# Linear attention scores taken in f32 from phiQ and V, in row tiles on four banks

## The chip, the cores and the metric

The kernel runs on the eight cores of one Trainium2 chip. Each core works on its own 4 of the 32 sequences and there is no traffic between cores, so the time of an execution is that of the slowest core, in device microseconds (us). Five engines of a core appear below: PE (TensorE, matmuls; PEld is its weight loading), DVE (VectorE), ACT (ScalarE), POOL (GpSimd) and SP (SyncE, which only issues transfers here). Each runs its own instruction list in order; they meet at semaphores. Less time is better.

## The reference

Two layers work on x (32 sequences x 128 tokens x 128 features) with a context of the same shape. Every sublayer begins with a layer norm and ends in a gated addition.

- Layer 0: causal softmax attention (16 heads of 8) from x to the context, then a mixture of 20 experts with the best two weighted.
- Layer 1: causal *linear* attention, then a three-layer product with weights of +1 and -1 (128 to 512 to 512 to 128).

The change is in the linear attention. Its reference, cut down:

```
phi(x) = elu(x) + 1                       # min(exp(x),1) for x<0, x+1 above
q, k = phi(x Wq + bq), phi(ctx Wk + bk);  v = ctx Wv + bv        # heads of 8
S_t = S_{t-1} + k_t outer v_t ;  Z_t = Z_{t-1} + k_t
out_t[j] = (sum_d q_t[d] S_t[j][d]) / (q_t[j] Z_t[j] + 1e-6)
```

In its head the carried state contracts the query with the *value* index: out_t[j] is the sum over tokens s up to t of k_s[j] * (v_s . q_t). So the "scores" of a head are V times phi(q), 128 x 128 per head and sequence, masked to s <= t and then multiplied by the keys.

## The kernel before

A core's 4 sequences form two halves of two. The order of work on each engine is a hand-written list of calls at the end of each engine's function; nothing is scheduled by a planner. All weights and activations stay in SBUF; eight banks of PSUM (M0, M1, S0 to S3, P0, P1, each 128 x 512 f32) are passed from stage to stage.

Layer 0's attention splits queries and keys into f16 high and low parts. `stack` on SP copies them by transfers so that one head's four parts (8 rows each) fill 32 partitions: a K=32 matmul then gives an almost f32 score. The linear attention of layer 1 does the same with V and phi(q):

- V1 comes early: PE writes P0, ACT writes the high part twice (`values1_high`), DVE the low part (L644 to L646) between the maxima of layer 0's attention, SP stacks it into Vst by four transfers of 32 KB.
- After layer 1's norm, per half h: PE transposes xn (L936) and multiplies by Wq (L1108); DVE takes min(q,0) (L769), ACT exp (L337), DVE max (L773) to give phiQ; ACT writes the high part of phiQ (L230 by L340), DVE the low part (L778), SP stacks both (L189). `denominators` on POOL (L547, L548) and `reciprocals` on DVE (L783) prepare the division.
- `linear_scores(b, pair)` on PE (L1121): for a sequence b and two of the four places, 8 f16 matmuls of K=32 into two banks, one of which DVE copies to SBUF with the mask (L790) and the other ACT (L354), which POOL then masks (L530). `weigh_keys(b)` (L1135) multiplies the masked scores of a sequence by the keys, 16 f32 matmuls in four column tiles.
- On DVE the division (L795), on PE the projection (L1046), on DVE the addition and the next norm (L801, L605 to L616), for half 0 and later for half 1.

Earlier, at the seam of layer 0's attention and mixture, DVE runs `mixture_input_low` (L685), `mlp_outer_weights` (L808 to L811, which prepare the weights of the last sublayer), the reciprocal and division of half 1 (L670, L671), the gate and then the mixture additions (L746). POOL at that time finishes the causal masks (L493) and `experts_low` (L499) and then waits for the next variance, which it raises to -1/2 in `inverse_deviation` (L455).

`keep_clock(n)` (L1104) issues n matmuls of 512 columns whose result nobody reads.

## Time and profile before

| | us |
|---|---|
| median of the two runs | 123.13 (122.61 to 123.64) |
| the profiled execution | 123.24 |
| its span on the slowest core (core 1) | 121.5 |
| spans of the other cores | 118.3 to 120.8 |
| busy on core 1: PE / DVE / ACT / POOL | 94.8 / 82.3 / 57.8 / 50.1 |
| 49 matmuls of `keep_clock` among PE's | 13.1 |
| mean granted TensorE clock, core 1 / core 4 | 0.911 / 1.000 |

The profiled execution's time is 1.74 us longer than its span: what lies before the first and behind the last instruction. No engine is busy throughout; the chain of work that ended last runs through PE for 43% of the span, DVE for 30%, ACT for 8% and POOL for 2%.

### The profile page before, as it was taken

How to read it: one execution, taken by the hardware profiler on the slowest of the kernel's cores; microseconds unless marked ns; L12 is line 12 of the kernel's file. 1: busy time of each engine (PE TensorE's matmuls, PEld its weight loads, DVE VectorE, ACT ScalarE, POOL GpSimd, SP SyncE). 2: the span in 40 equal slices, each digit the busy share in tenths (PEclk: the TensorE clock that was granted, in tenths of full speed). 3: DMA queues.
4: the chain of work that ended last, by engine and by line, in shares of the span. 5: the costliest groups of instructions: out<-in, count | busy, mean ns of one | idle time of the engine just before them, and what ended most of it. 6: DMA issues, size and time to landing. Idle time of an engine off the chain costs nothing.

```text
span 121.5 us, 2586 instructions; the slowest of 8 cores (118.3 to 121.5 us)
## 1 busy us (share of the span) xinstructions
PE 94.8 (78%) x973; PEld 55.7 (46%) x973; DVE 82.3 (68%) x219; ACT 57.8 (48%) x132; POOL 50.1 (41%) x104
## 2 busy tenths in 40 slices
PE   0197969999979785952789999929989886898981
PEld 0155527356656564530243334304443553695960
DVE  4447364577445944999979566998777978947541
ACT  2332754357898433901969187511226933513330
POOL 7209874048828229102015729560607914420000
PEclk9999955999999999999755699996799999999998
DMA  3799973001600000000000000000020300000011
GB/s 81 169 232 301 333 191 86 0 5 38 142 0 5 3 0 5 0 0 0 0 0 0 0 5 0 0 0 3 22 65 3 87 2 0 5 0 0 12 36 43
DMA packets 5960, 5.71 MB, mean 47 GB/s; under 512 B 828, under 2 KB 5564, under 8 KB 5820
## 3 DMA queue, kind: packets, MB, share of 16 engines
q1 hardware_dynamic: 5516, 4.87, 15.3%
q10 hardware_dynamic: 432, 0.67, 1.7%
q8 instruction: 8, 0.13, 0.4%
q14 instruction: 4, 0.03, 0.1%
HBM read 3.18 MB, written 0.26 MB: 28 GB/s over the span
## 4 chain that ended last, share of the span: by engine, by line
PE 43%; DVE 30%; issue 8%; ACT 8%; DMA 5%; POOL 2%; SPq 1%; DVEq 0%; POOLq 0%
PE M L1104 5%; DVE xn L616 5%; PE S L985 3%; PE P L1135 3%; DVE X L746 3%; PE S L1166 3%; DMA Qst<-QS 3%; DVE rden L670 3%; DVE rowmax L662 3%; PE S L1066 2%; POOL rstd L455 2%; DMA X<-in_x 2%; PE S L989 2%; DVE stats L605 2%; PE S L1068 2%
## 5 line engine op out<-in xcount | busy, mean ns | idle before, releaser
L455 POOL TENSOR_TENSOR rstd<-veps,halfneg 128x2 f32<-128x2 f32 x8 | 5.7, 713 | 29.5 <-DVE veps L611 29.5
L662 DVE TENSOR_REDUCE rowmax<-S 128x4 f32<-128x512 f32 x16 | 10.3, 686 | 9.5 <-PE S L989 9.5
L331 ACT ACTIVATE MIX<-S,gates 128x128 f32<-128x128 f32 x40 | 11.0, 374 | 7.5 <-DVE gates L724 3.8
L493 POOL TENSOR_SCALAR_AFFINE_SELECT EX<-EX 128x512 f32<-128x512 f32 x16 | 9.7, 636 | 9.4 <-ACT EX L300 9.4
L1104 PE MATMUL M<-WH,XH 128*128 128x512 f16 x49 | 13.1, 421 | 0.0
L746 DVE SCALAR_TENSOR_TENSOR X<-S,gates,X 128x128 f32<-128x128 f32 x28 | 9.3, 346 | 3.6 <-PE S L1068 3.3
L616 DVE TENSOR_SCALAR xn<-X,mv,rstd 128x128 f32<-128x128 f32 x16 | 8.8, 680 | 4.1 <-POOL rstd L455 4.1
L300 ACT ACTIVATE EX<-S 128x512 f32<-128x512 f32 x16 | 8.7, 595 | 5.5 <-PE S L1019 5.5
L516 POOL TENSOR_TENSOR MIX<-MIX 128x512 f32<-128x512 f32 x5 | 6.3, 1265 | 11.3 <-ACT MIX L331 11.2
L1066 PE MATMUL S<-WH,XH 128*128 128x512 f16 x17 | 7.4, 436 | 1.1 <-DVE X L746 0.9
L1104 PEld LDWEIGHTS M<-WH,XH 128*128 128x128 f16 x49 | 5.0, 107 | 6.7 <-issue 2.5
L1067 PE MATMUL S<-WL,XH 128*128 128x512 f16 x17 | 7.5, 439 | 0.0
L1068 PE MATMUL S<-WH,XL 128*128 128x512 f16 x17 | 7.5, 439 | 0.0
L985 PE MATMUL S<-later,idb 128*128 128x512 bf16 x16 | 6.1, 436 | 1.4 <-DMA Qst<-QS 1.2
L1038 PE MATMUL P<-EX,Vpad 128*32 128x128 f32 x128 | 6.6, 278 | 0.0
L922 PE MATMUL M<-ctxT,WA 128*128 128x256 f32 x4 | 2.3, 668 | 5.5 <-DMA WA<-in_wa 5.5
L1038 PE MATMUL P<-EX,OnesPad 128*32 128x128 f32 x128 | 6.4, 273 | 0.0
L936 PE MATMUL M<-idf,xn 128*128 128x128 f32 x12 | 2.4, 284 | 4.9 <-DVE xn L616 4.9
L499 POOL TENSOR_TENSOR WL<-We,WH 128x512 f16<-128x512 f32 x5 | 5.8, 1158 | 0.3 <-ACT WH L288 0.3
L530 POOL TENSOR_SCALAR_AFFINE_SELECT EX<-EX 128x512 f32<-128x512 f32 x8 | 4.9, 634 | 1.9 <-ACT EX L354 1.8
L1019 PE MATMUL S<-mT,sel 128*128 128x128 f16 x64 | 5.0, 220 | 0.8 <-ACT mT L292 0.7
L354 ACT COPY EX<-S 128x512 f32<-128x512 f32 x8 | 4.4, 587 | 2.4 <-PE S L1121 2.4
(212 smaller groups left out, 222.5 us busy)
## 6 DMA issues: line engine op xcount, KB each, us to landing
We<-in_We SPq DMA_DIRECT2D x1, 1280.0 KB, 10.2
Qst<-QS SPq DMA_DIRECT2D x16, 64.0 KB, 2.1
Kst<-KS SPq DMA_DIRECT2D x8, 64.0 KB, 4.4
Vst<-VS SPq DMA_DIRECT2D x4, 128.0 KB, 2.7
kbits<-in_kbits SPq DMA_DIRECT2D x1, 448.0 KB, 11.0
WB<-in_wb ACTq DMA_DIRECT2D x1, 400.0 KB, 6.3
ctxT<-in_ctxT ACTq DMA_DIRECT2D x2, 128.0 KB, 3.7
X<-in_x SPq DMA_DIRECT2D x2, 128.0 KB, 4.2
```

Source lines behind the costliest of these rows:

```text
L300: A.activation(EX[n % (2 * PLACES)][:, :, :].rearrange("s q t -> s (q t)"), AB[i % 2][:, :], ACT.Exp)\
L331: last = A.activation(MIX[SFIRST[h] + k][:, j, e * D:(e + 1) * D], AB[j][:, e * D:(e + 1) * D], ACT.Identity, scale=gates4[:, HB * h + j, ...
L455: g.tensor_tensor(rstd[:, half], veps[:, half], halfneg[:, half], ALU.pow).then_inc(S["ln_rstd"], 1)
L493: g.affine_select(out=ex[:, :, :], in_=ex[:, :, :], compare_op=ALU.is_ge, fill=0.0, base=0, pattern=[[0, QUADS], [1, T]], channel_multipli ...
L616: last = v.tensor_scalar(xn[:, b, :], X[:, b, :], mv[:, b, 0:1], rstd[:, b:b + 1], ALU.subtract, ALU.mult)
L662: vb.later(v.reduce_max(rowmax[:, b, i, :], VB[i % 2][:, :].rearrange("t (q s) -> t q s", q=QUADS), AX.X))
L746: ins = v.scalar_tensor_tensor(X[:, b, :], XP[n % len(XP)][:, e * D:(e + 1) * D], gates4[:, b, x:x + 1], X[:, b, :], ALU.mult, ALU.add)
L985: mm(VB[i % 2][:, :].rearrange("t (q s) -> t q s", q=QUADS), idb[:, :], later[:, :].unsqueeze(1).broadcast_to([T, QUADS, T]), start=True, ...
L1038: last = mm(P[h][quad(q), at:at + T], lhs, EX[n % (2 * PLACES)][:, q, :], start=(j, part, i) == (0, 0, 0), stop=(j, part, i) == (HB - 1, 1 ...
L1066: mm(ps[:, :], XH[:, cols(b)], high, start=True, stop=False)
L1068: return mm(ps[:, :], XL[:, cols(b)], high, start=False, stop=True)
L1104: mm(M0[:, :], XH[:, cols(0)], WH[:, 0:EQ, :].rearrange("d e n -> d (e n)"), start=True, stop=True)
```

## The change

- The scores of the linear attention are taken straight from f32 data. ACT writes V1 once, in f32 (`V1T`). POOL makes four copies of it (`Vz`), copy i with all rows zeroed but those 8 of each 32-row group that belong to place i; the 0/1 columns come with the table `sel32`, which gets four more columns.
- `linear_scores(b)` on PE is one call per sequence: 16 f32 matmuls of K=32, four row groups q on four banks (S0, S2, S1, S3), for each of the four places. It waits until all four banks of the sequence before are free. The bank now holds one row group with its four places, where before it held one place with its four row groups; `weigh_keys` indexes accordingly.
- Gone are the high and low parts of V1 and of layer 1's phiQ (two ACT, one of them resized; three DVE instructions), the 12 transfers that stacked them, a memset, and the factor 32 in the denominators.
- The lists are written in another order: PE takes the scores of sequence 0 before the transposes of half 1, with 8 and 8 `keep_clock` matmuls where 20, 8, 5 and 8 stood; ACT and DVE copy sequence 0's scores before they go on with half 1; on POOL `residual1` and the masks of sequence 0 come before `denominators(1)`.

```diff
@@ sb @@
-        QS, KS, VS = (sb(n, [D, TYPES, W], F16) for n in ("QS", "KS", "VS"))
-        Qst, Kst, Vst = (sb(n, [128, QUADS, W], F16) for n in ("Qst", "Kst", "Vst"))
+        QS, KS = (sb(n, [D, TYPES, W], F16) for n in ("QS", "KS"))
+        Qst, Kst = (sb(n, [128, QUADS, W], F16) for n in ("Qst", "Kst"))
+        V1T = sb("V1T", [D, W]); Vz = sb("Vz", [D, PLACES, W])
@@ SP @@
-            sp.wait_ge(S["v1_hi"], 1)
-            sp.wait_ge(S["v1_lo"], 1)
-            stack(Vst, VS, slice(0, W), "v_stacked")
-            for h in range(HALVES):
-                sp.wait_ge(S["q1_hi"], h + 1)
-                sp.wait_ge(S["q1_lo"], h + 1)
-                stack(Qst, QS, hcols(h), f"q1_stacked{h}")
@@ ACT @@
-                high_twice(VS, slice(0, 2), slice(0, W), P0[:, :], func=ACT.Identity, bias=bv1).then_inc(S["v1_hi"], 1)
+                A.activation(V1T[:, :], P0[:, :], ACT.Identity, bias=bv1).then_inc(S["v1_ready"], 1)
...
             turned(2, 0, M0)
             queries1_exp(0)
-            queries1_high(0)
+            linear_scores(0, 0)
+            linear_scores(0, 1)
             turned(2, 1, M0)
             queries1_exp(1)
-            queries1_high(1)
-            linear_scores(0, 0)
-            linear_scores(0, 1)
             linear_scores(1, 0)
@@ POOL @@
+            def values1_placed():
+
+                pool.wait_ge(S["v1_ready"], 1)
+                for i in range(PLACES):
+                    last = g.tensor_scalar(Vz[:, i, :], V1T[:, :], sel32[:, HEADS + i:HEADS + i + 1], None, ALU.mult)
+                last.then_inc(S["v1_placed"], 1)
...
-                g.tensor_scalar(d, d, EPS_LIN, SCALE1, ALU.add, ALU.mult).then_inc(S["den_ready"], 1)
+                g.tensor_scalar(d, d, EPS_LIN, None, ALU.add).then_inc(S["den_ready"], 1)
...
             experts_low(4)
+            values1_placed()
             inverse_deviation(1, 1)
...
-            for h in range(HALVES):
-                denominators(h)
-            for b in range(HB):
-                for pair in range(2):
-                    linear_masked(b, pair)
+            denominators(0)
+            for pair in range(2):
+                linear_masked(0, pair)
             for h in range(HALVES):
                 residual1(h)
+            denominators(1)
+            for pair in range(2):
+                linear_masked(1, pair)
@@ DVE @@
-            def values1_low():
-                dve.wait_ge(S["v1_hi"], 1)
-                v.scalar_tensor_tensor(VS[:, 2, :], P0[:, :], bv1, VS[:, 0, :], ALU.add, ALU.subtract).then_inc(S["v1_lo"], 1)
...
-            def queries1_low(h):
-                dve.wait_ge(S["q1_hi"], h + 1)
-                v.scalar_tensor_tensor(QS[:, 1, hcols(h)], phiQ[:, hcols(h)], SCALE1, QS[:, 0, hcols(h)], ALU.mult, ALU.subtract)\
-                    .then_inc(S["q1_lo"], 1)
...
@@ PE @@
-            def linear_scores(b, pair):
-
-                n = 2 * b + pair
-                if b % HB == 0 and pair == 0:
-                    pe.wait_ge(S[f"q1_stacked{b // HB}"], 16 * QUADS)
-                if n == 0:
-                    pe.wait_ge(S["v_stacked"], 16 * QUADS)
-                pe.wait_ge(S["vb_free"], LINV + max(n - 1, 0))
-                pe.wait_ge(S["ab_free"], LINA + n - 1)
-                for q in range(QUADS):
-                    for i, ps, done in ((2 * pair, VB[pair], "linv_ps"), (2 * pair + 1, AB[pair], "lina_ps")):
-                        last = mm(ps[:, cols(q)], Vst[quad(i), q, cols(b)], Qst[quad(i), q, cols(b)],
-                                  start=q == 0, stop=q == QUADS - 1, tile_position=(QROWS * i, 0))
-                        if q == QUADS - 1:
+            def linear_scores(b):
+
+                if b % HB == 0:
+                    pe.wait_ge(S["q1_phi"], b // HB + 1)
+                if b == 0:
+                    pe.wait_ge(S["v1_placed"], 1)
+                pe.wait_ge(S["vb_free"], LINV + 2 * b)
+                pe.wait_ge(S["ab_free"], LINA + 2 * b)
+                for i in range(PLACES):
+                    for q, ps, done in ((0, VB[0], "linv_ps"), (1, AB[0], "lina_ps"), (2, VB[1], "linv_ps"), (3, AB[1], "lina_ps")):
+                        last = mm(ps[:, cols(i)], Vz[quad(q), i, cols(b)], phiQ[quad(q), cols(b)], start=True, stop=True,
+                                  tile_position=(QROWS * q, 0))
+                        if i == PLACES - 1:
                             last.then_inc(S[done], 1)
...
-                        last = mm(P[h][quad(q), cols(j)], Kpad[:, b, q, i, :], EX[PLACES * (b % 2) + i][:, q, :],
+                        last = mm(P[h][quad(q), cols(j)], Kpad[:, b, q, i, :], EX[QUADS * (b % 2) + q][:, i, :],
```

The line numbers of the changed kernel are lower by 3 to 20 than those before. POOL's list behind the last `experts_low`, before (L499 `experts_low`, L455 `inverse_deviation`, L516 the first fold of the mixture):

```order
L499 TENSOR_TENSOR WL<-We,WH 128x512
L455 TENSOR_TENSOR rstd<-veps,halfneg 128x2
L516 TENSOR_TENSOR MIX<-MIX 128x2x256
```

and of the change:

```order
L487 TENSOR_TENSOR WL<-We,WH 128x512
L518 TENSOR_SCALAR Vz<-V1T,sel 128x512 x4
L443 TENSOR_TENSOR rstd<-veps,halfneg 128x2
L504 TENSOR_TENSOR MIX<-MIX 128x2x256
```

Four instructions over 128 x 512 f32 stand where POOL went on to wait for the variance.

DVE's list from the norm of half 1 to the division of half 0, before (L616 normalise, L783 reciprocals, L769 and L773 phiQ, L778 its low part, L790 the copies of the scores, L795 the division):

```order
L611 TENSOR_SCALAR veps<-mv 128x2
L778 SCALAR_TENSOR_TENSOR QS<-phiQ,QS 128x256
L616 TENSOR_SCALAR xn<-X,mv,rstd 128x128 x2
L783 RECIPROCAL rden<-rden 128x256
L769 TENSOR_SCALAR qmin<-P,WA 128x256
L773 SCALAR_TENSOR_TENSOR phiQ<-P,colq,qmin 128x256
L778 SCALAR_TENSOR_TENSOR QS<-phiQ,QS 128x256
L790 TENSOR_TENSOR EX<-S,triT 128x512 x4
L783 RECIPROCAL rden<-rden 128x256
L795 TENSOR_TENSOR On<-P,rden 128x256
```

and of the change:

```order
L608 TENSOR_SCALAR veps<-mv 128x2
L613 TENSOR_SCALAR xn<-X,mv,rstd 128x128 x2
L778 TENSOR_TENSOR EX<-S,triT 128x512 x2
L771 RECIPROCAL rden<-rden 128x256
L762 TENSOR_SCALAR qmin<-P,WA 128x256
L766 SCALAR_TENSOR_TENSOR phiQ<-P,colq,qmin 128x256
L778 TENSOR_TENSOR EX<-S,triT 128x512 x2
L771 RECIPROCAL rden<-rden 128x256
L783 TENSOR_TENSOR On<-P,rden 128x256
```

Two copies of scores and the first reciprocal now stand between the norm of half 1 and the queries of half 1.

PE's list from the queries of half 0, before (L1104 `keep_clock`, L936 transposes, L1108 queries, L1121 scores, L1135 `weigh_keys`, L1046 projection):

```order
L1108 MATMUL P<-xnT,WB 128x256
L1104 MATMUL M<-WH,XH 128x512 x20
L936 MATMUL M<-idf,xn 128x128 x2
L1108 MATMUL P<-xnT,WB 128x256
L1104 MATMUL M<-WH,XH 128x512 x8
L1121 MATMUL S<-Qst,Vst 128x128 x16
L1104 MATMUL M<-WH,XH 128x512 x5
L1121 MATMUL S<-Qst,Vst 128x128 x16
L1135 MATMUL P<-EX,Kpad 32x128 x32
L1046 MATMUL M<-WB,On 128x128 x2
L1121 MATMUL S<-Qst,Vst 128x128 x16
L1104 MATMUL M<-WH,XH 128x512 x8
```

and of the change:

```order
L1093 MATMUL P<-xnT,WB 128x256
L1089 MATMUL M<-WH,XH 128x512 x8
L1105 MATMUL S<-phiQ,Vz 128x128 x16
L921 MATMUL M<-idf,xn 128x128 x2
L1093 MATMUL P<-xnT,WB 128x256
L1105 MATMUL S<-phiQ,Vz 128x128 x16
L1119 MATMUL P<-EX,Kpad 32x128 x32
L1031 MATMUL M<-WB,On 128x128 x2
L1105 MATMUL S<-phiQ,Vz 128x128 x16
L1089 MATMUL M<-WH,XH 128x512 x8
```

25 of the `keep_clock` matmuls between the queries of half 0 and the keys' weighing are gone, and the scores of sequence 0 have moved ahead of the transposes.

## Rows read from the trace of the kernel before

**Rows 1.** All cores: span and mean granted TensorE clock of each.
```profile
core 1: 121.5 us, clock 0.911
...
core 4: 119.7 us, clock 1.000
```

**Rows 2.** Chain of waits of core 1: start, duration, what.
```profile
50.81 1.68 DVE rden L670
...
57.04 0.23 DVE gates L724
```

**Rows 3.** Timeline of core 1, POOL and DVE: start, duration, engine, line.
```profile
45.61 2.40 POOL L493 TENSOR_SCALAR_AFFINE_SELECT EX<-EX 128x512 f32<-128x512 f32 x4
45.69 1.23 DVE L616 TENSOR_SCALAR xn<-X,mv,rstd 128x128 f32<-128x128 f32 x2 [0.84 <-POOL rstd L455]
...
57.19 0.60 DVE L616 TENSOR_SCALAR xn<-X,mv,rstd 128x128 f32<-128x128 f32 x2
```

**Rows 4.** The same view: POOL's last experts_low, the DVE instructions beside and behind it.
```profile
47.98 1.16 POOL L499 TENSOR_TENSOR WL<-We,WH 128x512 f16<-128x512 f32 x1
...
48.36 1.06 DVE L685 TENSOR_TENSOR XL<-X2T,XH 128x256 f16<-128x256 f32 x1 [1.45 <-ACT XH L306]
...
49.41 0.41 DVE L809 TENSOR_SCALAR w<-kbits 128x512 f16<-128x512 uint8 x1
49.74 0.68 DVE L810 TENSOR_TENSOR w<-kbits 128x512 f16<-128x512 uint8 x1
50.45 0.35 DVE L811 TENSOR_SCALAR w<-w,sg 128x512 f16<-128x512 f16 x1
...
55.75 0.70 POOL L455 TENSOR_TENSOR rstd<-veps,halfneg 128x2 f32<-128x2 f32 x1 [6.61 <-DVE veps L611]
```

**Rows 5.** Timeline of core 1, early: V1's low part, and the maxima behind it on PE and DVE.
```profile
27.65 0.74 DVE L646 SCALAR_TENSOR_TENSOR VS<-P,WA,VS 128x512 f16<-128x512 f32 x1
...
27.91 0.40 PE L989 MATMUL S<-Kst,Qst 32*128 32x128 f16 x8
...
28.34 1.29 DVE L662 TENSOR_REDUCE rowmax<-S 128x4 f32<-128x512 f32 x2
```

**Rows 6.** Timeline of core 1, linear attention, DVE, POOL and PE.
```profile
86.84 1.24 DVE L616 TENSOR_SCALAR xn<-X,mv,rstd 128x128 f32<-128x128 f32 x2 [0.59 <-POOL rstd L455]
...
88.03 1.75 DVE L783 RECIPROCAL rden<-rden 128x256 f32<-128x256 f32 x1
...
90.25 0.48 DVE L769 TENSOR_SCALAR qmin<-P,WA 128x256 f32<-128x256 f32 x1 [0.46 <-PE P L1108]
...
91.22 0.48 DVE L773 SCALAR_TENSOR_TENSOR phiQ<-P,colq,qmin 128x256 f32<-128x256 f32 x1 [0.48 <-ACT qmin L337]
...
91.78 0.74 POOL L547 TENSOR_TENSOR rden<-phiQ,zT 128x256 f32<-128x256 f32 x1 [3.79 <-DVE phiQ L773]
...
92.74 2.48 DVE L790 TENSOR_TENSOR EX<-S,triT 128x512 f32<-128x512 f32 x4
...
93.16 1.22 POOL L530 TENSOR_SCALAR_AFFINE_SELECT EX<-EX 128x512 f32<-128x512 f32 x2
...
95.93 1.08 PE L1135 MATMUL P<-EX,Kpad 128*32 128x128 f32 x32 [0.37 <-issue]
```

**Rows 7.** The same view, PE: the scores, the projection, the transposes behind the norms.
```profile
81.16 0.44 PE L936 MATMUL M<-idf,xn 128*128 128x128 f32 x2 [1.96 <-DVE xn L616]
...
91.80 0.42 PE L1121 MATMUL S<-Qst,Vst 32*128 32x128 f16 x16
...
97.62 0.71 PE L1046 MATMUL M<-WB,On 128*128 128x128 f32 x4 [0.61 <-DVE On L795]
...
101.89 0.44 PE L936 MATMUL M<-idf,xn 128*128 128x128 f32 x2 [1.12 <-DVE xn L616]
```

**Rows 8.** Core 1 by stretches: length, busy PE, PEld, DVE, ACT, POOL, granted clock, DMA.
```profile
79.00:82.00 3.00, 0.63 (x3) 0.20 (x2) 2.96 (x8) 0.37 (x1) 1.94 (x2) 1.00 0.00 0
82.00:86.00 4.00, 3.94 (x11) 1.66 (x12) 3.39 (x13) 1.05 (x3) 0.00 (x1) 0.61 0.01 2
```

More of the change, by code:

```diff
@@ L1282, in head_rows @@
     head = np.arange(HEADS)
[L1283 removed]
+    row = np.arange(128)[:, None]
+    places = row % QROWS // HD == np.arange(PLACES)
+    return np.concatenate([row == QROWS * (head // QUADS) + head % QUADS, places], axis=1).astype(np.float32)
 def kernel(**inputs):
```

45 lines of the change are left out of this document (16 added, 29 removed).

## The prediction, written before the changed kernel had run

> **What bounds the kernel now.** I read the spans of all cores first [rows 1]: core 1 is the slowest with 121.5 us at a mean clock of 0.911, core 4 never left the high clock and needs 119.7. So the state of TensorE's clock is worth some 2 us between equal programs, and the slowest core sets the time. Then the chain of waits and the timelines, in two places.
>
> At the seam between attention and mixture DVE has no gap: from the low part of the mixture's input through L809 to L811, the reciprocal at 50.81 [rows 2] and the gate at 57.04 one instruction follows the other, and the mixture waits for that gate. POOL has nothing to do in that time: behind `experts_low`, which ends at 49.14, it stands idle for 6.61 us until the variance comes [rows 4].
>
> In the linear attention DVE, POOL and PE hand over to each other: norm of half 1 (ends 88.08), reciprocal of half 0, queries of half 1 at 90.25 and 91.22, their denominators on POOL from 91.78, then POOL's four masks from 93.16 on, then `weigh_keys(1)`, which waits for the last of them, at 95.93 [rows 6]. The stacked copies are ahead of the scores at 91.80 [rows 7], but PE comes there from `keep_clock` without a pause: the transfers are hidden by 28 such matmuls.
>
> **The change, part by part.** The sum is made against the profiled execution, 123.24 us, which is 1.74 above its span and 0.11 above the median of 123.13.
>
> *V1 without its parts.* ACT writes half as many columns, DVE's low part (0.74 us, from 27.65) goes. But DVE's next maxima, at 28.34, read what PE was writing from 27.91 to 28.31 [rows 5], so DVE would have waited for PE there anyway. I count 0, at best -0.3 (if ACT's shorter write brings something forward). The transfers, the memset and the factor 32 cost nobody now: 0.
>
> *Four copies on POOL.* They land in the 6.61 us that POOL is idle, so POOL's own list is not late. One such instruction is not in the trace; the nearest are POOL's masks of 512 columns, four in 2.40 us [rows 3], 0.60 each; the dearer bound is L499, 1.16 for 512 columns with two inputs [rows 4]. So POOL works from 49.14 to about 51.5, at most 53.8.
>
> DVE is then where it has L809, L810 and L811 to do, and POOL and DVE get in each other's way. Two normalising instructions took 0.60 us at 57.19 with POOL idle and 1.23 beside POOL's masks, each ending right behind one mask [rows 3]; L685 began at 48.36 and ended at 49.42, 0.28 behind the end of L499 [rows 4]. So a DVE instruction that meets such a POOL instruction waits for its end, and gets in before the next one. The page "SBUF — State Buffer" of the Trainium skill (its part on the two sides of SBUF) says the same of a port pair that both share: whoever starts first has it for the whole instruction, and on DVE's side it concerns only instructions in a two-port mode or with two SBUF inputs. By that page L809, L810 and L811 each wait out at most one POOL instruction, +1.8, and the reciprocal behind them, which reads PSUM, never waits.
>
> L808 handles one column, and the reciprocal comes when POOL is at its last copy, so three instructions count, each waiting out up to one POOL instruction of 0.60: 1.8 us at most by the cheap price, 3.5 by the dear one, 0 if DVE always gets in first. I take 1.5, since the first wait is partly under way when L809 comes at 49.41. DVE has no slack from there to the gate, so all of it arrives: **+1.5** (0 to +3.5).
>
> *First half of the linear attention.* Without low part and stacking, sequence 0's scores can run at phiQ of half 0, beside the norm of half 1. But DVE now does their two copies and the reciprocal between the norm and the queries of half 1. From 88.08: two copies at 0.62 (four took 2.48) to 89.35, the reciprocal 1.75 to 91.1, where before q was read at 90.25. The path from there is the old one: min, exp, max (1.45) to 92.6, denominators (1.4, from 91.78 to the first mask) to 94.0, then POOL only has two masks left (1.22) where before it had all four: 95.2. So `weigh_keys(1)` starts at 95.25 instead of 95.93: -0.7. On a core whose transposes did not wait for `keep_clock` the norm ends earlier and the gain is nearer to -0.2. **-0.5** (-0.8 to 0).
>
> *f32 scores.* Before, 16 f16 matmuls of K=32 took 0.42 us with their tail [rows 7]. No f32 row tile is in the trace. The nearest are the f32 column tiles of `weigh_keys`: 16 matmuls, four at a time, 1.08 us [rows 6]. I take that: four row groups on four banks are as independent as the four column groups. The other end is one matmul at a time at 0.27 (1.08 for four rounds), 16 of them 4.3 us. In half 0 the calls lie ahead of waits; for sequence 2 the extra 0.65 goes into the 1.12 that PE idles before the transposes at 101.89 [rows 7]; for sequence 3 it is late, because all four banks must be free and the call is longer: **+0.5** (0 to +0.8).
>
> So the linear attention as such comes to 0: what it gives in half 0 it gives back in sequence 3.
>
> *The clock.* PE takes sequence 1's scores and `weigh_keys(0)` (1.1 each) right behind the queries of half 1, which it ends at about 89.7. Behind them, from 91.9, PE has nothing until `weigh_keys(1)` at 95.25: a hole of 3.3 us, where 25 `keep_clock` matmuls stood in this region. Before, PE idled for 1.96 us ahead of the transposes at 81.16 [rows 7], had worked 0.63 of 3.0 us there, and the granted clock of the next stretch was 0.61, that is 1.2 GHz for most of it [rows 8]; core 4 passed a like place at 2.4. So a hole of 2 us can do it, and one of 3.3 will on most cores. Then `weigh_keys(1)` and the projection (1.08 and 0.71) take up to twice as long, +1.8 on the path, and scores and `keep_clock` ahead of the next transposes can eat the rest of the idle 1.12 and more, +0.8. I take **+1.0** (0 to +2.6), as seldom all of it is hit.
>
> Sum: 1.5 - 0.5 + 0.5 + 1.0 = +2.5, so 123.24 + 2.5 = **125.7 us**.
>
> **Rivals.**
> - *Only one of the two costs comes* (POOL's copies slip past DVE, or the clock holds). For it: core 4 held its clock through an idle PE; the cheap end of either bound is 0. 123.24 + 1.0 to 1.5 = about 124.4.
> - *Not slower: DVE goes first.* The place is 49.14, the end of `experts_low`. If L685, which is waiting there, and then L809 to L811 keep the way to SBUF between them and POOL's copies queue behind, DVE loses nothing; POOL has 6.61 us for 2.4 us of work and is not late either. This decides against the lock when a waiting DVE instruction is always served before the next POOL one and holds it into the following. With a clock that holds because the f32 scores keep PE busier, what is left is -0.5 + 0.5: 123.2; with a call for sequence 3 that is hidden, 122.7. Against it: L616 shows that POOL's masks went on at 0.60 each while DVE waited.
> - *Faster.* The span of core 4, 119.7, shows what a core does with no low stretch. If the shifted phases spare all cores the low clock, the time is 119.7 + 1.74 - 0.5 = about 121, and under 120.7 with nothing given back in sequence 3. Against it: the change takes PE work away and makes DVE's stretch ahead of the gate, in which PE waits, longer.
> - *The loads of the row tiles go one by one.* Then a call takes 4.3 us: sequence 1 moves `weigh_keys(1)` to 96.2 (+0.3), sequence 2 exceeds the idle time by 2.1, sequence 3 adds 3.5; with the copies' 1.5 that is 123.24 + 7.4 = 130.6. Against it: before, 16 f16 row tiles with 16 loads took 0.42. The page "TensorE: Matmul & The Clock Gate" of the Trainium skill (on LDWEIGHTS) says that a 32x128 load takes as long as a 128x128 one, which speaks for this rival where loads can't overlap; the page "TensorEngine Tiling (Array Packing)" (key properties) says that different tiles load and multiply in parallel, which speaks against it.
>
> **How the numbers follow.** Forecast 0.42; one cost only 0.23; DVE first 0.17; faster 0.09; one by one 0.09. The forecast's own range is 124.9 to 127.5. With the first two rivals the range that leaves 2 in 10 out is 122.7 to 127.6: below it lies the faster case, above it the one-by-one case. This kernel's measurement can tell about 2% from no change, so the bounds are 120.7 and 125.6. Slower: somewhat over half of the forecast (0.25), the one-by-one case and a little of the second: 0.37. Faster: most of its case, 0.08. Within: 0.55.
>
> **What would show it.** Right: in the timeline of the changed kernel DVE's L809 to L811 end near 52.3 instead of 50.81, each just behind one of the Vz instructions, and the gates come 1.5 later; the 16 score matmuls take about 1.1 us; DVE's q-min of half 1 stands behind the reciprocal; PE idles over 3 us before the second `weigh_keys`, and the granted clock falls there on most cores. Wrong: DVE's three instructions keep their times; the clock stays at 1.00 from 86 to 106; a call of scores over 2 us; or a slowest core whose span is set by another low stretch, in the mixture, than here.

## The result: slower by 5%

The changed kernel takes 129.95 us (median of 11 runs, 128.17 to 131.39), the kernel before 123.29 (10 runs, 122.61 to 125.23) on the same chips. The ratio is 1.050, with a 95% interval of 1.044 to 1.056. The forecast was 125.7 with a range to 127.6: its sum had the right sign, and the time lies 4.2 us above it and outside the range.

The profiled execution of the changed kernel took 128.84 us. Its cores, where the kernel before had 118.3 to 121.5 us [rows 1] (the columns are the span and the mean granted TensorE clock):

```profile
core 1: 123.0 us, clock 0.931
core 2: 127.1 us, clock 0.864
...
core 6: 120.9 us, clock 0.956
core 7: 125.6 us, clock 0.905
```

The eight cores run the same program and differ by 6.2 us. A comparison of slowest with slowest would mix what the change does with which core happened to be hit. So I cut each core's trace at the same instructions and took means over the eight cores (us):

| stretch | before | after | difference |
|---|---|---|---|
| start to the variance ahead of the mixture (1) | 46.09 | 46.48 | +0.4 |
| to the gates of half 0: DVE's seam (2) | 12.42 | 13.60 | +1.2 |
| mixture, to layer 1's norm of half 0 (3) | 21.24 | 20.90 | -0.3 |
| to the start of `weigh_keys(1)` (4) | 14.60 | 14.42 | -0.2 |
| projection and addition of half 0 (5) | 2.86 | 3.61 | +0.75 |
| to the first input of the last sublayer (6) | 3.58 | 4.70 | +1.1 |
| to the end of sequence 3's `weigh_keys` (7) | 3.44 | 4.24 | +0.8 |
| the last sublayer and the rest (8) | 15.73 | 15.71 | 0 |
| whole span, mean of 8 cores | 119.96 | 123.67 | +3.7 |
| whole span, slowest core | 121.5 | 127.1 | +5.6 |

Stretch 2 is the same on all eight cores of either kernel within 0.03 us. Stretch 1 lies between 44.9 and 47.5 before and 45.2 and 47.5 after; stretch 3 between 20.1 and 23.8 before and 20.1 and 23.4 after. Over all runs the mean core span is 119.4 us before (standard error 0.1) and 124.9 after (0.3), so +5.5; the slowest core lies 2.3 above that mean before and 3.1 after. Together that is 6.3 of the 6.7 us between the medians. Ratios and their intervals here and below use the fast runs alone, those in which no die was longer than the other at a lower clock; medians and mean cores are over all runs, and the fast ones alone give the same +5.5.

**The seam.** The chain of waits of core 2 (start, duration, what) now runs through three instructions that took 0.41, 0.68 and 0.35 us before [rows 4]:

```profile
51.94 0.77 DVE w L797
...
52.71 0.61 DVE w L798
...
53.35 0.80 DVE w L799
...
54.15 1.68 DVE rden L663
```

The timeline of that core (start, duration, engine, line) shows what stood beside them, and the list of the costliest groups (busy us, mean ns of one) its size:

```profile
51.59 6.39 POOL L518 TENSOR_SCALAR Vz<-V1T,sel 128x512 f32<-128x512 f32 x4
...
51.86 0.85 DVE L797 TENSOR_SCALAR w<-kbits 128x512 f16<-128x512 uint8 x1
...
56.65 0.50 DVE L695 SCALAR_TENSOR_TENSOR Gmarks<-Gshifted,rank 128x40 f32<-128x40 f32 x1
```
```profile
L518 POOL TENSOR_SCALAR Vz<-V1T,sel 128x512 f32<-128x512 f32 x4 | 6.4, 1610 | 0.0
```

One copy takes 1.61 us, not 0.60, so the four fill POOL's idle 6.61 us almost wholly. L797 and L799 are held up by some 0.45 us each; L798, which has two inputs in SBUF, is not; L695, which takes 0.20 before, loses 0.3. That is the 1.2 us of stretch 2. Neither L797 nor L799 waits for a copy to end. POOL's first two copies, seen one by one on the same core:

```profile
51.59 1.75 POOL L518 TENSOR_SCALAR Vz<-V1T,sel 128x512 f32<-128x512 f32 x1
...
53.32 1.58 POOL L518 TENSOR_SCALAR Vz<-V1T,sel 128x512 f32<-128x512 f32 x1
```

L797 runs from 51.86 to 52.71, inside the first copy, which ends 0.6 later, and L799 from 53.35 to 54.15, inside the second; so it is on all eight cores.

**The linear attention.** The timeline of PE on core 7:

```profile
85.86 1.17 PE L1105 MATMUL S<-phiQ,Vz 32*128 32x128 f32 x32
...
91.42 1.08 PE L1119 MATMUL P<-EX,Kpad 128*32 128x128 f32 x32
96.23 1.93 PE L1119 MATMUL P<-EX,Kpad 128*32 128x128 f32 x32 [3.73 <-issue]
98.76 1.22 PE L1031 MATMUL M<-WB,On 128*128 128x128 f32 x4 [0.60 <-DVE On L783]
99.92 2.09 PE L1105 MATMUL S<-phiQ,Vz 32*128 32x128 f32 x32
```

A call of the f32 scores takes 1.17 us at the high clock (16 matmuls; the trace has two records for an f32 one). Ahead of the second `weigh_keys` PE has a hole of 3.73 us, where it had 0.37 before [rows 6]. Behind the hole the same two pieces take 1.93 and 1.22, where [rows 6, 7] have 1.08 and 0.71. The stretches of that core (length, busy PE, PEld, DVE, ACT, POOL, granted clock, DMA) say why:

```profile
92.00:96.00 4.00, 0.50 (x20) 0.23 (x10) 2.92 (x5) 3.37 (x4) 2.68 (x4) 0.87 0.00 0
96.00:100.00 4.00, 3.17 (x40) 2.52 (x40) 1.05 (x2) 0.00 (x0) 0.13 (x1) 0.50 0.02 4
```

The granted clock is 0.50, that is 1.2 instead of 2.4 GHz, as long as PE is behind that hole. Summed over stretches 4 to 7 a core spends 11.1 us at the low clock on the mean of the eight, before 1.3. Only cores 1 and 6 keep stretches 5 and 6 at 2.86 and 3.60.

### The profile page after: what moved, and what is told of

Read it like the earlier page. It is cut to its first block, busy times and chain, and to the rows that moved or that the text cites. A ratio compares the mean times of both kernels' runs of the same rounds, so it can differ in the third digit from the quotient of the medians.

```text
span 127.1 us, 2643 instructions; the slowest of 8 cores (120.9 to 127.1 us)
## 1 busy us (share of the span) xinstructions
PE 97.1 (76%) x1012; PEld 59.0 (46%) x1012; DVE 81.8 (64%) x215; ACT 56.0 (44%) x130; POOL 57.4 (45%) x108
## 4 chain that ended last, share of the span: by engine, by line
PE 38%; DVE 29%; issue 13%; ACT 6%; DMA 6%; POOL 4%; SPq 1%; POOLq 0%; DVEq 0%
DMA Qst<-QS 4%; DVE xn L613 4%; PE S L970 3%; PE P L1119 3%; POOL rstd L443 3%; PE S L1150 3%; DVE rden L663 3%; DVE rowmax L655 3%; PE S L1105 2%; PE S L1051 2%; PE M L1089 2%; PE S L974 2%; DMA X<-in_x 2%; PE M L1031 2%; DVE EX L778 2%
## 5 line engine op out<-in xcount | busy, mean ns | idle before, releaser
L344 ACT COPY EX<-S 128x512 f32<-128x512 f32 x8 | 4.3, 590 | 10.2 <-PE S L1105 10.2
L1089 PE MATMUL M<-WH,XH 128*128 128x512 f16 x24 | 8.2, 507 | 0.0
L1119 PE MATMUL P<-EX,Kpad 128*32 128x128 f32 x128 | 5.0, 304 | 2.2 <-issue 2.2
L1105 PE MATMUL S<-phiQ,Vz 32*128 32x128 f32 x128 | 6.5, 360 | 0.0
L518 POOL TENSOR_SCALAR Vz<-V1T,sel 128x512 f32<-128x512 f32 x4 | 6.4, 1610 | 0.0
L1105 PEld LDWEIGHTS S<-phiQ,Vz 32*128 32x128 f32 x128 | 5.6, 254 | 1.7 <-issue 1.7
```

What stands on the lines that cost most here:

```text
L1089: mm(M0[:, :], XH[:, cols(0)], WH[:, 0:EQ, :].rearrange("d e n -> d (e n)"), start=True, stop=True)
L1105: last = mm(ps[:, cols(i)], Vz[quad(q), i, cols(b)], phiQ[quad(q), cols(b)], start=True, stop=True, tile_position=(QROWS * q, 0))
L1119: last = mm(P[h][quad(q), cols(j)], Kpad[:, b, q, i, :], EX[QUADS * (b % 2) + q][:, i, :], start=(j, i) == (0, 0), stop=(j, i) == (HB - 1, ...
```

## The experiments

The theory after the result: **A** DVE's seam is longer by 1.2 us because POOL's copies hold up DVE; **B** PE's holes in the linear attention, left by the 25 `keep_clock` matmuls that went, lower its clock, for about 2 us; **C** sequence 3's scores come late, for 0.8 us; **D** the longer seam also lengthens PE's holes ahead of the gate and costs clock in the mixture. The rivals: the f32 matmuls or POOL's work itself cause the low clock; the transfers that were removed mattered; the time lies in the spread of the start.

The expectations, written before their runs, use other letters: their theory L is A here; their C is B; their S says that the f32 scores and their wait for four banks make the loss; their M is the low clock that PE's holes ahead of the mixture cost in either kernel, and their M2 is D.

"Mean core" below is the span, averaged over the cores and all runs of a kernel, with its standard error; "time" is the median in us. The time of before is that of the same batch. Line numbers are those of the changed kernel.

**a1_fill: the fillers back.**

```diff
             linear_scores(0)
+            keep_clock(8)
             transposes(2, 1, M0)
...
             weigh_keys(0)
+            keep_clock(14)
             weigh_keys(1)
```

> The changed kernel with 22 keep_clock matmuls put back: 8 between the scores of sequence 0 and the transposes of half 1, 14 between the two weigh_keys of half 0. If the low clock in the linear attention makes most of the loss (theory C), the granted clock stays at 1.00 from there to the end on most cores, the stretch from the sum with the attention (L789) to the first MLP input is back at 3.6 us on all cores (5.0 to 5.3 on five of them now), and the median falls by 2.5 to 4 us, to 126 to 127.5. If the f32 scores and their wait for four banks make it (theory S), it falls by less than 1 us, as the 14 matmuls only fill a hole.

Time 128.02 (4 runs; before 124.23), mean core 123.8 (0.5). Stretch 5 is 2.86 and stretch 6 is 3.60 on all cores, exactly the values of before: of what the change adds there, +1.9, nothing is left, with f32 scores and all. The stretches of core 0:

```profile
92.00:96.00 4.00, 3.94 (x46) 1.83 (x34) 2.91 (x5) 3.37 (x4) 2.49 (x5) 1.00 0.01 4
96.00:100.00 4.00, 2.88 (x69) 2.40 (x70) 2.31 (x6) 0.00 (x0) 0.42 (x1) 1.00 0.00 0
```

So B holds for these two stretches. The sum does not come out, and the median misses what was expected: the mean core falls by 1.1 and not by 2. In this profile a core is at the low clock for 7.2 us in stretches 2 and 3 together, for 5.1 in the changed kernel's, and stretch 3 is 21.68 for 20.90; stretch 7 is 4.41 for 4.24. A stretch far ahead takes back half of what the fillers gave.

**a2_two: the same POOL instructions with two operators.** Nothing else is changed; the second one multiplies by 1.

```diff
-    last = g.tensor_scalar(Vz[:, i, :], V1T[:, :], sel32[:, HEADS + i:HEADS + i + 1], None, ALU.mult)
+    last = g.tensor_scalar(Vz[:, i, :], V1T[:, :], sel32[:, HEADS + i:HEADS + i + 1], 1.0, ALU.mult, ALU.mult)
...
-    g.tensor_scalar(d, d, EPS_LIN, None, ALU.add)
+    g.tensor_scalar(d, d, EPS_LIN, 1.0, ALU.add, ALU.mult)
```

> The changed kernel with POOL's four Vz instructions and the denominators in the form with two operators (times the column, times 1.0). The Vz instructions took 1.61 us each with one operator, where 0.60 was forecast, and the denominators went from 0.40 to 0.88 when they lost their second operator. If the form with one operator is what is slow, they now take about 0.8 us each and the denominators 0.40 again. The median falls by 0.3 to 0.8 us (0.45 in each denominator, of which the second is on the path; less overlap with DVE at L797 to L799). If the length lies in the operand that is a column, the Vz keep 1.6 us and the median moves by less than 0.4.

Time 128.33 (4 runs; before 124.23), mean core 123.1 (0.4). The instructions of core 0 in the changed kernel, then in this one (least, median, most ns; when):

```profile
L518 POOL TENSOR_SCALAR Vz<-V1T,sel x4: 1558/1568/1748, 51.6 to 56.4; 128x512 f32<-128x512 f32 x4
L543 POOL TENSOR_SCALAR rden<-rden x2: 848/864/879, 90.9 to 96.6; 128x256 f32<-128x256 f32 x2
```
```profile
L518 POOL TENSOR_SCALAR Vz<-V1T,sel x4: 687/790/1368, 53.0 to 55.9; 128x512 f32<-128x512 f32 x4
L543 POOL TENSOR_SCALAR rden<-rden x2: 404/404/404, 92.0 to 97.8; 128x256 f32<-128x256 f32 x2
```

An operation more, and half the time. This holds at the denominators too, where the change had dropped the factor 32 and so made the instruction twice as long. There it shows: stretch 4 is 13.89 us on the mean with the second operator, 14.42 without. DVE's seam shrinks from 13.60 to 13.12: less POOL work, less delay, but not gone. The DVE delay of 0.70 for 3.6 us of POOL and of 1.19 for 6.4 fits A.

**b1_vz: the copies alone, in the kernel before.** Their result is not read.

```diff
             experts_low(4)
+            for h in range(HALVES):
+                pool.wait_ge(S[f"ctx_in{h}"], 16)
+            for i in range(PLACES):
+                g.tensor_scalar(Vz[:, i, :], ctxT[:, :], sel32[:, i:i + 1], None, ALU.mult)
             inverse_deviation(1, 1)
```

> The kernel before with four POOL instructions of the size and form of the Vz ones added behind the last experts_low (their result is not used). If POOL holds DVE up there (theory L), the time from the low part of the mixture's input (L685) to the gates grows from 7.85 to about 9.0 us on every core, L809 and L811 double, and the median rises by 1.0 to 1.5 us, to 124.3 to 124.8. If the gates' delay in the change came from elsewhere, the median stays within 0.3 us.

Time 126.98 (5 runs; before 124.23), mean core 122.6 (0.6; before 119.6 in this batch, 119.4 in all). The seam is 13.60 on every core, as in the changed kernel, and the same instructions are late (core 0, timeline):

```profile
48.96 0.84 DVE L814 TENSOR_SCALAR w<-kbits 128x512 f16<-128x512 uint8 x1
49.73 0.68 DVE L815 TENSOR_TENSOR w<-kbits 128x512 f16<-128x512 uint8 x1
50.44 0.80 DVE L816 TENSOR_SCALAR w<-w,sg 128x512 f16<-128x512 f16 x1
```

A stands by itself: four unused POOL instructions cost 1.2 us in the seam. But the mean core lost 3.1, and stretches 5 to 7 are as before. The low clock takes 8.5 us per core in stretches 2 and 3 together and took 3.4. Core 5's stretches:

```profile
55.00:59.00 4.00, 3.40 (x10) 1.33 (x9) 3.72 (x21) 0.18 (x1) 2.00 (x2) 0.50 0.00 0
59.00:63.00 4.00, 3.74 (x10) 1.40 (x11) 3.18 (x13) 2.67 (x7) 0.00 (x0) 0.50 0.00 0
```

The later division also makes PE wait longer ahead of the projection of half 1. That wait is 2.15 or 2.16 us here on all eight cores, and 1.26 to 1.28 before (timelines of PE: before, core 5; then the changed kernel, cores 2 and 5):

```profile
55.42 0.71 PE L1046 MATMUL M<-WA,On 128*128 128x128 f32 x4 [1.26 <-DVE On L671]
```
```profile
56.32 0.71 PE L1031 MATMUL M<-WA,On 128*128 128x128 f32 x4 [2.15 <-DVE On L664]
```
```profile
55.43 1.23 PE L1031 MATMUL M<-WA,On 128*128 128x128 f32 x4 [2.15 <-DVE On L664]
```

On core 5 the projection itself is already at the low clock. Over all profiles without fillers ahead of the mixture this separates cleanly: 27 of the 40 cores with the longer seam (changed kernel, a1_fill, a2_two, b1_vz, c2_seq3) are at the low clock for over 3 us within stretch 2, and none of the 40 with a seam of 12.4 (before, b2_nokeep, c1_moved, c3_best, c4_noorder). So D's mechanism, which no step of the prediction had, is in the traces. Its price is less sure. Stretch 3 is 21.64 us on the mean of the first five profiles and 20.87 on that of the other five, so +0.8 (0.3); in the profiled execution of b1_vz it is +0.5, and the mean core there is 2.0 above before's and not 3.1.

**b2_nokeep: the fillers alone out of the kernel before** (25 of the 33 `keep_clock` matmuls ahead of `weigh_keys(1)`).

```diff
-            keep_clock(20)
+            keep_clock(8)
...
-            keep_clock(8)
             linear_scores(0, 0)
             linear_scores(0, 1)
-            keep_clock(5)
```

> The kernel before with 25 keep_clock matmuls fewer (8, 0, 0 where 20, 8, 5 stood), all else as it was. Theory C: PE has holes there, at least half of the cores lose the clock between the queries of half 0 and the MLP, and the median rises by 1.5 to 3.5 us. Theory S: the sparing of PE time lets the transposes of half 1 and the scores start earlier, the median is the same or up to 0.5 us lower.

Time 125.38 (4 runs; before 124.23), mean core 121.4 (0.1), +1.9. All cores fall to the low clock in the linear attention, 10.2 us each (11.1 on the mean in the changed kernel), though the scores are f16 and no instruction of the change is there. Core 0, stretches and the transposes of half 1:

```profile
86.00:90.00 4.00, 2.47 (x20) 1.16 (x20) 2.59 (x3) 0.85 (x3) 0.01 (x1) 0.50 0.22 49
90.00:94.00 4.00, 2.32 (x40) 1.79 (x44) 3.30 (x6) 3.16 (x6) 3.41 (x6) 0.50 0.22 47
```
```profile
85.97 0.69 PE L936 MATMUL M<-idf,xn 128*128 128x128 f32 x2 [3.65 <-DVE xn L616]
```

With a1_fill this settles B from both sides: taking the fillers out brings the low clock, putting them back keeps it away, and it needs no f32 scores. Where it falls and what it costs do differ: here 9.3 of the 10.2 us lie in stretch 4, which grows by 0.9, stretch 5 grows by 0.5, and stretch 6 stays at 3.58; in the changed kernel it is stretches 5 and 6 that grow, by 1.9.

**c1_moved: the copies elsewhere.** Copies and denominators with two operators as in a2_two; two copies between `experts_low(0)` and `causal(0, 0)`, two between `causal(1, 1)` and `causal(2, 0)`, where DVE works on PSUM.

```diff
             experts_low(0)
+            values1_placed((0, 1))
             causal(0, 0)
...
             causal(1, 1)
+            values1_placed((2, 3))
             causal(2, 0)
...
             experts_low(4)
-            values1_placed()
```

> The changed kernel with the Vz instructions in the form with two operators and in two gaps of POOL in layer 0's attention: two ahead of the first causal masks, two behind the masks of sequence 1. Theory L (POOL's copies hold up DVE ahead of the gate, 1.19 us): the stretch from the variance of norm 1 to the gates is back at 12.4 us on all cores (13.6 in the change, 13.1 with two operators in the old place) and nothing else in the attention grows; core spans fall by 1.2 on the mean directly, and more if the clock falls less often in the mixture behind it. If the copies cost the same wherever they stand, the start up to the variance of norm 1 is over a microsecond longer instead.

Time 126.09 (4 runs; before 123.47), ratio 1.020 (1.009 to 1.031), mean core 121.0 (0.3). The seam is 12.41 on all cores, the value of before. So it is a matter of place: the same two-operator copies cost the seam 0.7 us where they stood and nothing here. The mean core is 2.1 below a2_two, where only the place differs; 0.7 of that is the seam. B is smaller here than in the changed kernel (stretches 5 and 6 are 3.09 and 3.68, and the low clock in the linear attention takes 6.8 us per core for 11.1). The faster denominators bring `weigh_keys(1)` forward, with 13.89 for 14.42 in stretch 4, but a2_two has that too, with 3.56 and 4.12 in stretches 5 and 6, so the rest is not explained. C is whole, with 4.39.

**c2_seq3: sequence 3's scores ahead of the transposes.**

```diff
-            linear_scores(2, 0)
-            normalise(3, 0)
-            linear_scores(2, 1)
+            linear_scores(2, 0)
+            linear_scores(2, 1)
+            normalise(3, 0)
...
             keep_clock(8)
-            transposes(3, 0, M0)
             linear_scores(3)
+            transposes(3, 0, M0)
```

> The changed kernel with sequence 3's scores ahead of the transposes on PE, and both of DVE's copies of sequence 2 ahead of the norm of half 0. Theory S (the four-bank wait and the longer f32 call of sequence 3 cost 0.75 to 0.97 us between the first MLP input and the last weigh_keys): that stretch falls from 4.2 to 4.4 us to about 3.4, while the stretch before it grows by 0.3 at most; the spans fall by 0.5 to 0.9 on the mean, within the noise of the median. If the f32 call itself is the cost, the sum of the two stretches stays the same.

Time 129.80 (4 runs; before 123.47), ratio 1.055 (1.044 to 1.066), mean core 124.6 (0.4): no gain. Stretch 7 is back at 3.43, so C names the right call; but stretch 6 rises to 3.99 to 6.52, as the call (1.17 us, or 2.09 at the low clock) now stands in front of the transposes. On the mean the two stretches take 8.83 together, 8.94 in the changed kernel: the delay is moved. Only where the clock holds is something won, 7.42 (cores 4 and 6) for 8.01 (cores 1 and 6 of the changed kernel).

**c3_best: all repairs at once**: c1_moved and c2_seq3 (not shown again in the diff), DVE's list reordered, and fillers at two places.

```diff
             normalise(2, 1)
-            linear_scores(0, 0)
-            linear_scores(0, 1)
             reciprocals(0)
+            linear_scores(0, 0)
             queries1_min(1)
+            linear_scores(0, 1)
             queries1_phi(1)
...
             linear_scores(0)
+            keep_clock(8)
             transposes(2, 1, M0)
...
             linear_queries(1)
+            keep_clock(8)
             linear_scores(1)
```

> All repairs together: copies moved and with two operators, sequence 3 earlier, 8 keep_clock behind the scores of sequence 0 and 8 ahead of those of sequence 1, and on DVE the first reciprocal straight behind the norm of half 1, with the copies of sequence 0 around the queries. If the linear attention is shorter without stacking once its side effects are gone: gates as before (12.4), norm to weigh_keys(1) 13.3 to 13.6 us (14.4 before), the sum behind it as before; clock at 1.00 in the linear attention; the median 0.5 to 1.5 us below the kernel before. If something in the f32 path costs by itself, it stays 1 us or more above.

Time 124.48 (12 runs; before 123.47), ratio 1.007 (1.001 to 1.013), mean core 119.9 (0.2). Seam 12.41, stretch 4 13.57, stretch 5 2.86, stretch 7 3.43, each the same on all cores: over stretches 4 to 7 the linear attention is 0.6 us shorter than before. Still not the 0.5 to 1.5 us faster that were expected: the mean core is 0.4 above before's. The stretches do not show why (its start is longer by 0.8 in the profile, a part that varies by over 3 us between its cores; the whole profiled execution is 0.7 shorter on the mean core than before's).

**c4_noorder: the same without the reordering on DVE**, fillers as in a1_fill.

> As c3_best, but DVE's order in the linear attention as in the change (copies and reciprocal ahead of the queries of half 1) and the 14 keep_clock matmuls between the two weigh_keys instead. It tells what DVE's order is worth: the norm of half 0 to weigh_keys(1) should be 13.9 us, 0.4 to 0.7 longer than in c3_best. If the order is worth nothing, both are equal within 0.1.

Time 124.95 (4 runs; before 123.47), mean core 120.1 (0.5). Stretch 4 is 13.91 on the mean where c3_best has 13.57: the order on DVE is worth 0.35 us, too little for the times to show. The fillers differ too, but c1_moved, with this order and none of them, has 13.89.

**d1_beforemix: fillers ahead of the mixture, in the kernel before.** In this kernel PE waits 1.27 us for the division and 2.33 for the gate (timeline of core 1); the change makes the first 2.15 and, where the clock holds, the second 2.63 (core 2). Before D can be priced, one has to know what those holes cost already.

```diff
             gate_logits(0)
+            keep_clock(5)
             project_out(1, "o_ready", Wo0, M1, "y_ps")
...
+            keep_clock(10)
             gates_turned(0)
```

> The kernel before with 15 more keep_clock matmuls in PE's two holes ahead of the mixture (5 before the projection of half 1, 10 before the gates are turned; the holes are 1.27 and 2.33 us). Theory M: the low clock in the mixture, which lengthens the stretch from the gates to the norm behind them from 20.1 to up to 23.9 us on some cores, comes from these holes. Then that stretch is 20.1 on all cores, the gates' time unchanged at 12.4, the mean span falls by about 1 us and the median by 1.5 to 2.5 us. If the low clock comes from the mixture's own waits, nothing changes, or the fillers delay the projection and the gates and cost up to 1 us.

Time 121.66 (13 runs; before 123.26), ratio 0.993 (0.989 to 0.997), mean core 118.6 (0.1), -0.9. The fastest kernel of this study, level with d2_bestmix below, is the old one with 15 matmuls whose result nobody reads. Core 1's stretches in before and here:

```profile
54.00:58.00 4.00, 1.67 (x9) 0.70 (x8) 3.82 (x21) 0.69 (x3) 0.70 (x1) 1.00 0.00 0
58.00:62.00 4.00, 2.94 (x9) 0.64 (x7) 3.92 (x15) 2.63 (x6) 0.00 (x0) 0.62 0.00 0
62.00:66.00 4.00, 3.60 (x10) 1.67 (x10) 3.02 (x10) 3.97 (x12) 1.99 (x2) 0.50 0.00 0
```
```profile
54.00:58.00 4.00, 3.92 (x21) 1.92 (x20) 3.69 (x21) 0.24 (x1) 0.70 (x1) 1.00 0.00 0
58.00:62.00 4.00, 2.94 (x14) 1.05 (x12) 3.89 (x16) 3.14 (x7) 0.00 (x0) 1.00 0.00 0
62.00:66.00 4.00, 3.44 (x17) 1.65 (x17) 3.76 (x14) 3.82 (x12) 2.00 (x2) 1.00 0.00 0
```

Before, PE is busy for 1.67 of 4.00 us around the gate and then granted 0.62 and 0.50; with the fillers it is busy for 3.92 and keeps 1.00. The mixture takes 20.23 us on the mean instead of 21.24. The page "TensorE: Matmul & The Clock Gate" of the Trainium skill ("HAM oscillation") describes a kernel in which each of PE's waits drops its clock, so that the next matmuls start slow. The trace agrees that waits inside a kernel do this, at 0.9 us of 119.4.

**d4_vzmix: b1_vz with such fillers** (9 and 10, as the seam is longer).

> The kernel before with the four POOL instructions (b1_vz, +3.1 on the mean span, of which only 1.2 stand in the stretch up to the gates) and 19 fillers. M2: the mean span is then 1.2 us above d1_beforemix and no more. If POOL's instructions cost elsewhere, it stays 2 us or more above.

Time 123.20 (9 runs; before 123.26), ratio 1.005 (1.000 to 1.010), mean core 120.0 (0.1). Between d1_beforemix and this only the copies and four fillers differ: +1.4, of which the seam is 1.19. Without fillers the same copies cost 3.1 (0.6). So with PE kept busy little more than the direct cost is left, and what hung on the copies through the clock is 1.8 (0.6) by these spans. That POOL's work itself lowers the clock is ruled out: the copies are here, and no core is at the low clock in stretch 2.

**d2_bestmix: c3_best with 5 and 10 fillers ahead of the mixture.**

> The repaired kernel (c3_best) with the same 15 fillers. Theory M: 20.1 us from the gates to the norm on all cores, and with the 0.5 us that its linear attention is shorter than before's a median 2 to 3 us below the kernel before. If theory M is wrong: as c3_best, within 0.7% of before.

Time 121.93 (12 runs; before 123.26), ratio 0.993 (0.990 to 0.997), mean core 118.6 (0.2). No core spends any time at the low clock from the seam to sequence 3. It is as fast as d1_beforemix, not faster, and 1.3 us below before where 2 to 3 were expected. The exchange of stacking for f32 row tiles, together with the new orders of the lists, gains 0.8 us up to `weigh_keys(1)` (stretch 4 is 13.59, before at the high clock 14.42) and gives 0.4 back in stretch 6 (3.99 to 3.58).

**d3_aftermix: the changed kernel with 9 and 10 fillers ahead of the mixture.**

> The changed kernel with 19 fillers there (9 and 10). Theory M2: POOL's hold on DVE also makes PE wait longer ahead of the gate, and so the low clock in the mixture more frequent, which is why the change costs more than its stages' 1.2 + 0.8 and the linear attention's clock. Then the stretch behind the gates is 20.1 on all cores and the median falls by 1.5 to 2.5 us, to about 128. If the rest of the loss is the linear attention's clock alone, it falls by less than 1.

Time 127.58 (4 runs; before 123.26), ratio 1.040 (1.032 to 1.047), mean core 124.0 (0.5), which is 0.9 below the changed kernel. With the mixture at the high clock on seven of eight cores (20.22 on the mean), the rest can be read off against d1_beforemix, where it is seven too (20.23): seam +1.2, stretch 4 -0.05, 5 +1.2, 6 +1.15, 7 +0.83, start +0.5. B is the largest term.

**e1_allfill: the changed kernel with the fillers of a1_fill and of d3_aftermix.** If A to D are all, it should be d1_beforemix plus 1.2 and 0.97.

> The changed kernel with the fillers of a1_fill in the linear attention and those of d3_aftermix ahead of the mixture, nothing else repaired. If the loss is the clock in two places plus the two direct costs, the granted clock is 1.00 from 26 us to the end on nearly all cores, and the mean span exceeds that of d1_beforemix (118.6) by what the stages show: 1.2 up to the gates and 0.97 at sequence 3, so 120.6 to 120.9, with a median near 123.9. A mean span above 121.5 would leave a cost that no stage shows.

Time 124.85 (6 runs; before 123.27), ratio 1.014 (1.010 to 1.017), mean core 121.5 (0.1). The change's 5% shrink to 1.4% by 41 matmuls without a result. To d1_beforemix it is 2.9 on the mean core, more than was expected; the seam and stretch 7 account for 2.2, as both sizes are exact on all cores. 0.7 is left. From DVE's first instruction on x to the first maxima of layer 0 the eleven profiles of kernels with the change's data and lists need 16.86 us on the mean (standard error 0.11), the five of before's kind 16.43 (0.13), so 0.4 may be a later start; which transfer or instruction causes it was not tried and stays open, as does the remainder. No run takes the 12 transfers out by themselves, so the rival that they matter is bounded by these 0.7 us and not refuted.

**e2_turned: d2_bestmix with sequence 3's scores behind the transposes again.**

> d2_bestmix with half 0's transposes ahead of sequence 3's scores on PE again; DVE's copies of sequence 2 stay ahead of the norm. Expected: the stretch up to the first MLP input 3.6 instead of 3.99, the next one 3.6 to 3.9 instead of 3.43. If the gain is larger than the loss, the median falls by up to 0.2 us below d2_bestmix; if f32 scores need the earlier start, it rises by as much.

Time 122.33 (12 runs; before 123.27), ratio 0.995 (0.991 to 0.999), mean core 119.3 (0.1), which is 0.7 above d2_bestmix. Stretches 6 and 7 are 3.58 and 4.18 together 7.76, in d2_bestmix 7.42, before 7.02. Ahead of the transposes or behind them, the longer call shows; its place is worth 0.35, its length at least 0.4.

## Why the prediction was wrong, step by step

- **Where the kernel is bound** was read rightly: the seam on DVE, the hand-over in the linear attention, and the clock as a property that differs between equal cores. What was not drawn from [rows 1] is that the time is the maximum over eight such cores. The sum was made on core 1's path. The measured median rose by 6.7, the mean core by 5.5; 0.8 of the other 1.2 is the wider spread between the cores. A cost that comes on some cores only belongs in the sum by what it does to the slowest.
- **V1 without its parts, 0**: no sign of a gain in stretch 1 (+0.4, within its scatter). For V1 the step stands within what the runs can tell, with the 0.4 to 0.7 us named above open. The factor 32 was put at 0 in the same step, and that was wrong: without it the denominators take 0.86 us and not 0.40, which costs 0.5 in stretch 4 (a2_two).
- **The copies on POOL, +1.5 (0 to 3.5)**: measured +1.19, on every core, in two kernels. That the copies delay DVE and that all of it arrives at the gate holds; the way does not. An instruction took 1.61 and not 0.60: the nearest row by shape [rows 3] was another kind of operation, and even the dear bound, 1.16 from [rows 4], was too low. And L809 to L811 did not wait for the ends of POOL's instructions, as the forecast and its sign of being right had it: three such waits of up to 1.61 would come to as much as 4.8. Two of the three were held up by 0.45 and ended in the middle of a copy, the one with two inputs in SBUF not at all. Two errors that cancelled; that the number came near is luck. The page "SBUF — State Buffer" of the Trainium skill ("SBUF: two separate sides") has the later one of the two blocked for the whole instruction, and by that rule the three waits would have been up to 4.8 us together. The trace does not agree, with 1.19 in all and nothing on the instruction with two inputs in SBUF, and the measurement decides.
- **What hangs on the copies** was the step left out. I wrote that all of the 1.5 arrives at the gate, and asked only what DVE does, not what PE, which waits for that gate, does in the longer hole. The wait grew from 1.27 to 2.15 us, and the low clock came inside the seam, as b1_vz shows. What that is worth is not settled: fillers ahead of the mixture gain 0.9 in the changed kernel (0.5) and 0.9 in the kernel before (0.15), so by this pair the extra part is 0; by stretch 3 of ten profiles it is 0.8 (0.3); by b1_vz and d4_vzmix 1.8 (0.6). The list of signs at the end of the prediction did name a low stretch in the mixture as what would prove it wrong, without a price.
- **First half of the linear attention, -0.5**: -0.2 over eight cores, which is inside the stated -0.8 to 0 and under half of the size, and DVE's q-min stands behind the reciprocal as forecast. With the second operator back in the denominators the stretch is 13.89, where the kernel before has 14.42 on the cores at the high clock, so the order of work was read rightly, and the longer denominators took the gain away.
- **f32 scores, 1.08 us a call**: 1.17. The nearest row was the right one, and the rival of loads one by one (4.3 us) fell; its time, 130.6, was the nearest of all to the result, for a reason that is not there. The page "TensorEngine Tiling (Array Packing)" of the Trainium skill ("Key Properties") has different tiles load and multiply in parallel; by that rule the trace agrees, with 16 f32 matmuls in four row groups in 1.17 us.
- **Sequence 3, +0.5 (0 to 0.8)**: +0.75 where its core is at the low clock and +0.97 at the high one (e1_allfill), near or above the upper end. The call alone accounts for 0.55 (1.17 for 0.62, which the f16 call of sequence 3 takes on cores 3 and 4 of before; the 0.42 of [rows 7] is a call of half 0), and it starts later, as it needs all four banks: its wait ends at the second copy of sequence 2. I had that in the words and not in the number.
- **The clock in the linear attention, +1.0 (0 to 2.6)**: the mechanism, the place and the 3.3 us hole (3.73 on core 7) were right; the size is the main miss. The same range was worked out as 1.8 on the path and 0.8 at the transposes, and then I took 1.0 since "it is seldom all of it". It was nearly all of it, on six of eight cores: +1.9 on the mean of the profile, +2.35 in d3_aftermix, up to 3.0 on a core. With six cores in eight hit, the slowest core is a hit one, so the term should have been its upper end. This is the step that failed most. The stated range hid it as well: the upper ends of the four terms (3.5, 0, 0.8 and 2.6) add up to 130.1, above the measured time, while the range ended at 127.6.

With 1.2 - 0.2 + 0.8 + 2.1, the direct terms as measured (the clock between its 1.9 and 2.35), the sum is 3.9 of the mean core's 5.5. The remaining 1.6 are 0.4 to 0.7 in the start, and 0 to 1.8 of clock in the mixture; the scatter between runs (0.3) doesn't let me divide it further. Of the other rivals, that DVE goes first fell with the +1.19 of the seam, and that all cores are spared the low clock fell with the 11.1 us at it.

## What to carry to other kernels

Where eight equal cores differ by a few per cent, look at TensorE's holes first: ask of every edit, also of one on another engine, how long PE will now wait and what it did just before, and price a lower clock by the core that is hit, since the slowest one sets the time. A filler that stands in a list is part of the design; before it is taken out with the work around it, put it back in one experiment. And a repair that brings a changed kernel level with the old one is only worth having if the same repair does nothing for the old one: here 15 fillers made the kernel before as fast as the best version of the change.

## What the runs showed of the hardware

- POOL's TENSOR_SCALAR with one operator takes about twice as long as with two: 1.61 and 0.79 us (median; 0.69 to 1.37 beside DVE's work) for 512 f32 columns, 0.86 and 0.40 for 256 (the kernel before, with two, has 0.40 to 0.47).
- DVE beside a long POOL instruction: the delay grew less than POOL's work. 6.4 us of POOL cost DVE 1.19 in 12.4, 3.6 us cost 0.70. A TENSOR_TENSOR with two SBUF inputs (f16 from uint8) took 0.68 beside it, as without. That is no rule for two inputs: L685, with two SBUF inputs in f32, took 1.06 beside POOL's `experts_low` in either kernel and 0.41 at 59.51 on core 1 of before, with POOL idle.
- Row tiles in f32: 16 matmuls of K=32 and 128 columns, four row groups on four banks, took 1.17 us at 2.4 GHz and 2.09 at 1.2.
- A seam longer by 0.7 to 1.2 us on DVE (in b1_vz it makes PE's wait 2.15 us instead of 1.27) brought a low clock within the seam on 27 of 40 cores, against none of 40.
- Holes of 1.27 and 2.33 us with 1.67 of 4.00 us busy between them were followed by a granted clock of 0.50 on some cores and not on others, in one execution of one program.
